# Attention after a gated layer: keys turned in 32x32 blocks, a rotary table per unit, normalisation after the value product, and weight groups loaded ahead

## What was changed

Cached keys: four transfers bring each 32-row page with its blocks of 32 features stacked on the partitions (pieces of 128 bytes), and VectorE turns each 32x32 block in SBUF; ScalarE and GpSimd make the halves from there. The probabilities stay unnormalised; VectorE takes the reciprocals of the four sums at once, they go to DRAM and come back spread over all partitions, ScalarE lays them out by head, and VectorE multiplies the output in PSUM. The rotary table is written to DRAM once and read back for each unit. GpSimd takes over the cosine products, the sum and the low halves of cached keys, and half of the low halves of new weights; ScalarE takes the key's scaling. The stage has four slots, so a head's Wqkv is loaded half a head ahead. The value products and the output start on the high half. In the first layer, groups 1 to 3 of the quantised weight go where the rotary table lay and are loaded before the group ahead is finished; the last down weights are issued ahead of Wqkv.

```diff
-        rope_tab = keep("rope_tab", [P, 4, B, D])
...
+        rope_tab = l0_sb("rope_tab", [P, 4, B, D])
         key_i = e_sb[:, 1, :].bitcast(I32)
         tb_raw = prep[0:PAIR, 8, :]
+        spare = rope_tab[:, :, :, :].rearrange("p k b d -> p (k b d)").rearrange("p (r n) -> p r n", n=HID)
...
-        stage = l1_sb("stage", [P, 2, QKV])
+        stage = l1_sb("stage", [P, C, QKV])
...
+        rope = l1_sb("rope", [P, 2, 4, D])
+        k_raw = l1_sb("k_raw", [P, L])
+        v_raw = l1_sb("v_raw", [P, LC, D])
...
+        total = l1_sb("total", [P, 2, REP])
+        inv = l1_sb("inv", [P, 2, REP])
+        k_turned = l1_sb("k_turned", [P, L])
+        inv_row = l1_sb("inv_row", [P, QW])
+        inv_wide = q_sin
...
+        def group_row(g, n):
+            return prep[:, n, :] if g == 0 else spare[:, 3 * (g % 2) + n, :]
...
+                    sp.dma_start(rope_dram, rope_tab[:, :, :, :]).then_inc(S["rope_in"], 16)
+                elif g == 1:
+                    sp.wait_ge(S["rope_in"], 16)
+                    sp.wait_ge(S["leaf_step"], 1)
                 else:
-                    sp.wait_ge(S["w2_ready"], g)
-                load(prep[:, 0, :], ins["W2T"][:, g, :], S["w2_in"])
-                load(prep[:, 1, :], scale_dram[0, g, :].partition_broadcast(P), S["w2_in"])
-                load(prep[:, 2, :], scale_dram[1, g, :].partition_broadcast(P), S["w2_in"])
+                    sp.wait_ge(S["leaf_step"], 2 * g - 1)
+                load(group_row(g, 0), ins["W2T"][:, g, :], S["w2_in"])
+                load(group_row(g, 1), scale_dram[0, g, :].partition_broadcast(P), S["w2_in"])
+                load(group_row(g, 2), scale_dram[1, g, :].partition_broadcast(P), S["w2_in"])
...
+                if q in (17, 20):
+                    store_group(q // 3 - 5)
+                if q in (16, 19, 21):
+                    load_group(q // 3 - 4)
                 copy_keys(2 if q < FC else 5)
-                if q in (16, 19, 21):
-                    store_group(q // 3 - 5)
-                    load_group(q // 3 - 4)
-            copy_keys(3)
+            copy_keys(5)
...
-                sp.dma_start(k_raw[:, :, :], of_head(k_pages, u)).then_inc(k_load, 16)
+                pages = k_pages[u.seq, :, :, :].rearrange("(i r) h d -> r i (h d)", r=PSIZE)
+                for j in range(D // PSIZE):
+                    sp.dma_start(k_raw[j * PSIZE:(j + 1) * PSIZE, :].rearrange("r (i c) -> r i c", c=PSIZE),
+                                 pages[:, :, bass.ds(u.head * D + j * PSIZE, PSIZE)]).then_inc(k_load, 16)
...
+            def load_rope(u):
+                if u.k >= 1:
+                    sp.wait_ge(S["qsin"], (u + -1).count(3, 1))
+                sp.dma_start(rope[:, u.k % 2, :, :], rope_dram[:, :, u.seq, :]).then_inc(S["rope_in"], 16)
             first = Unit(0)
+            store_group(2)
             for n in range(3, FC):
-                if n == 3:
+                load_wd(CH + n)
+                if n == 4:
                     sp.wait_ge(S["gate_up"], 4 * FC)
-                    load_wqkv(first, 0)
-                    load_wqkv(first, 1)
+                    for c in range(C):
+                        load_wqkv(first, c)
                     load_k(first)
-                load_wd(CH + n)
                 if n == 5:
+                    load_v(first)
+                    sp.wait_ge(S["rope_in"], 16)
+                    load_rope(first)
+                if n == 6:
                     store_group(3)
-                    for c in (2, 3):
-                        sp.wait_ge(S["wqkv_l"], c - 1)
-                        load_wqkv(first, c)
-                    load_v(first)
...
+            def load_next_in(u):
+                if 0 <= u.k < UNITS - B and u.seq == HALF:
+                    sp.wait_ge(S["wo_l"], REP + 2 * u.head)
+                    if u.head:
+                        sp.wait_ge(S["w_low_pool"], 4 * u.head)
+                    for c in range(C):
+                        load_wqkv(u + HALF, c)
+            def load_next_out(u):
                 if u.new_head():
...
+                    sp.wait_ge(S["w_low_pool"], 4 * u.head - 2)
+                    sp.wait_ge(S["wqkv_l"], C + 2 * u.head)
+                    for h in range(REP):
+                        load_wo(u, h)
+            def put_inv(u):
+                if u.exists():
+                    sp.wait_ge(S["inverted"], u.count(1, 1))
+                    sp.dma_start(inv_dram[u.k % 2], inv[:, u.k % 2, :]).then_inc(S["inv_put"], 16)
+            def spread_inv(u):
+                if u.exists():
+                    sp.wait_ge(S["inv_put"], u.count(16, 16))
+                    sp.dma_start(inv_row[:, :], inv_dram[u.k % 2].rearrange("t h -> (t h)").partition_broadcast(P)
+                                 ).then_inc(S["inv_in"], 16)
             def step(u):
-                load_out(u + -3, 3)
-                load_out(u + -1, 0)
-                if u.exists() and (u.k > 0):
-                    load_k(u)
-                load_in(u + 4, 0)
-                load_out(u + -1, 1)
-                if (u + -1).exists() and (u.k > 1):
+                put_inv(u + -2)
+                if (u + -1).exists() and u.k > 1:
                     load_v(u + -1)
-                load_in(u + 1, 2)
-                load_in(u + 1, 3)
-                load_in(u + 4, 1)
-                load_out(u + -1, 2)
+                load_next_out(u)
+                spread_inv(u + -2)
+                if (u + 1).exists():
+                    load_rope(u + 1)
+                    load_k(u + 1)
+                load_next_in(u)
                 if u.k < B - 1:
-                    copy_keys(8)
+                    copy_keys(9)
...
+            def low_w(u, c):
+                if u.new_head():
+                    pool.wait_ge(S["wqkv_h"], u.heads(C, c + 1))
+                    pool.tensor_tensor(wl[:, c, :], stage[:, c, :], wh[:, c, :].bitcast(F32), ALU.subtract
+                                       ).then_inc(S["w_low_pool"], 1)
...
+                tab = rope[:, u.k % 2, :, :]
+                pool.wait_ge(S["rope_in"], u.count(16, 32))
                 pool.wait_ge(S["q_copied"], u.count(1, 1))
...
                 for s in range(2):
                     pool.tensor_tensor(
                         dst[:, :, s, :], src[:, :, 1 - s, :],
-                        rope_tab[:, 1, b, s * 64:(s + 1) * 64].unsqueeze(1).to_broadcast([P, REP, 64]),
+                        tab[:, 1, s * 64:(s + 1) * 64].unsqueeze(1).to_broadcast([P, REP, 64]),
                         ALU.mult).then_inc(S["qsin"], 1)
-                pool.wait_ge(S["qsin"], u.count(2, 2))
-                pool.wait_ge(S["qcos"], u.count(1, 1))
+                if u.back(1):
+                    pool.wait_ge(S["qT"], u.count(1, 0))
+                pool.tensor_tensor(q_cos[:, :].rearrange("p (h d) -> p h d", h=REP),
+                                   q_sb[:, :].rearrange("p (h d) -> p h d", h=REP),
+                                   tab[:, 0, :].unsqueeze(1).to_broadcast([P, REP, D]),
+                                   ALU.mult).then_inc(S["qsin"], 1)
+                pool.wait_ge(S["qsin"], u.count(3, 3))
                 pool.tensor_tensor(q_cos[:, :], q_cos[:, :], q_sin[:, :], ALU.add).then_inc(S["qrope"], 1)
                 pool.wait_ge(S["k_copied"], u.count(1, 1))
...
                     pool.wait_ge(S["ksum"], u.count(1, 0))
                 for s in range(2):
                     pool.tensor_tensor(k_sin[:, s * 64:(s + 1) * 64], k_sb[:, (1 - s) * 64:(2 - s) * 64],
-                                       rope_tab[:, 3, b, s * 64:(s + 1) * 64], ALU.mult).then_inc(S["ksin"], 1)
-                if u.k < B - 1:
-                    copy_values(4)
+                                       tab[:, 3, s * 64:(s + 1) * 64], ALU.mult).then_inc(S["ksin"], 1)
+                if u.back(1):
+                    pool.wait_ge(S["knT"], u.count(1, 0))
+                pool.tensor_tensor(k_cos[:, :], k_sb[:, :], tab[:, 2, :], ALU.mult).then_inc(S["ksin"], 1)
+                pool.wait_ge(S["ksin"], u.count(3, 3))
+                pool.tensor_tensor(k_cos[:, :], k_cos[:, :], k_sin[:, :], ALU.add).then_inc(S["ksum"], 1)
                 pool.wait_ge(S["k_var"], u.count(1, 1))
                 if u.back(2):
                     pool.wait_ge(S["krope"], u.count(1, -1))
                 pool.tensor_tensor(rstd[:, u.k % 2, REP:REP + 1], var[:, u.k % 2, REP:REP + 1], half_neg[:, 0:1],
                                    ALU.pow).then_inc(S["k_pow"], 1)
+                pool.wait_ge(S["kch"], u.count(1, 1))
+                pool.tensor_tensor(kTl[:, u.k % 2, 0:L], k_turned[:, :], kTh[:, u.k % 2, 0:L].bitcast(F32), ALU.subtract
+                                   ).then_inc(S["kcl"], 1)
+                if u.k < B - 1:
+                    copy_values(3)
+                for c in range(2):
+                    low_w(u + 1, c)
+                for h in range(2, REP):
+                    low_wo(u + -2, h)
...
```

(213 more changed lines are left out.)

170 lines of the change are left out of this document (60 added, 110 removed).

## The program it belongs to

```python
x = x + L0(x)   # SiLU-gated MLP, 512 -> 1376 -> 512, with a rank-16 adapter per sequence
x = x + L1(x)   # attention, below
x = x + L2(x)   # linear; its weight is quantised by scale and codebook, plus a low-rank delta
x = x + L3(x)   # linear, one 512 x 512 weight per sequence

# L1: 32 query heads, 8 key/value heads, D = 128; 512 cached keys in 16 pages of 32, and 128 new ones
q = rope(rmsnorm(x @ Wq.T) , pos); k = rope(rmsnorm(x @ Wk.T), pos); v = x @ Wv.T
k_all = concat([k_cache[block_table], k]); v_all = concat([v_cache[block_table], v])
scores = where(valid, q @ k_all.T / sqrt(D), -1e30)
o = softmax(scores) @ v_all
y = o @ Wo.T

# L2
normalized = (weight + lora_delta) / scale
w_eff = codebook[searchsorted(thresholds, normalized)] * scale + lora_delta   # straight-through form
```

## Where the time went without the edit

| what | value |
|---|---|
| median of 3 runs | 1467.12 us (1466.37 to 1467.58) |
| the profiled execution's own time | 1467.91 us |
| its span in the profile | 1466.3 us |
| busy over the span: TensorE, VectorE, ScalarE, GpSimd | 96%, 78%, 68%, 34% |
| busy in 500 to 600 us (attention): the same | 99.7, 85.5, 75.0, 37.6 us of 100 |
| TensorE busy in 150 to 175 us, granted clock | 21.7 us, 0.86 |
| in 225 to 250 us | 19.2 us, 1.00 |
| in 275 to 300 us (first units of attention) | 16.3 us, 0.73 |
| in 1400 to 1466 us (last two layers) | 57.6 us, 0.95 |

### One profiled run, no edit

The page is one execution under the profiler, slowest core; times in us unless marked ns, Lnnn a source line. Parts: engine busy times, 40 slices in busy tenths (PEclk is TensorE's granted clock), DMA queues, the critical chain, the costliest instruction groups (busy, mean ns, idle before and its releaser), DMA issues.

```text
span 1466.3 us, 26921 instructions
## 1 busy us (share of the span) xinstructions
PE 1409.2 (96%) x8068; PEld 1220.0 (83%) x8068; DVE 1147.8 (78%) x2779; ACT 996.6 (68%) x1986; POOL 505.0 (34%) x688
## 2 busy tenths in 40 slices
PE   7899998699999999999999999999999999999888
PEld 5788776588888888888888888888888888888767
DVE  4787576477888788888887888888888888888656
ACT  5666554466777777777767777777677777776643
POOL 5322221344434333333343333333433333334200
PEclk9999999899999999999999999999999999999889
DMA  7677766234312121112111211112112112111224
GB/s 192 225 224 260 225 183 196 83 105 142 104 37 62 46 59 52 55 33 66 44 51 34 68 44 55 46 46 62 41 51 65 52 33 70 44 30 30 101 80 150
DMA packets 102852, 130.01 MB, mean 89 GB/s; under 512 B 11973, under 2 KB 78150, under 8 KB 97334
## 3 DMA queue, kind: packets, MB, share of 16 engines
q1 hardware_dynamic: 97184, 108.70, 24.1%
q0 software_dynamic: 5376, 19.60, 4.7%
q10 hardware_dynamic: 150, 0.01, 0.0%
HBM read 125.11 MB, written 36.72 MB: 110 GB/s over the span
## 4 chain that ended last, share of the span: by engine, by line
PE 85%; DVE 6%; issue 2%; DMA 2%; ACT 2%; POOL 1%; SPq 1%; POOLq 0%; ACTq 0%; DVEq 0%
PE proj_ps L1278 18%; PE sc L1318 15%; PE o_ps L1355 14%; PE proj_ps L1376 12%; PE ring L1337 9%; PE sc L1089 5%; PE o_ps L1089 3%; PE proj_ps L1089 3%; PE ring L1391 2%; PE ring L1403 2%; DMA prep<-scale_dram 2%; DVE pTl L1840 1%; PE ring L1111 1%; PE ring L1174 1%; SPq L327 1%
## 5 line engine op out<-in xcount | busy, mean ns | idle before, releaser
L1840 DVE TENSOR_TENSOR pTl<-ring,pTh 128x512 fp32r<-128x512 f32 x320 | 215.2, 689 | 81.7 <-ACT pTh L914 76.7
L896 ACT ACTIVATE p_sb<-p_sb,bias,rstd 128x640 f32<-128x640 f32 x256 | 235.9, 922 | 44.0 <-DVE bias L1816 44.0
L648 POOL TENSOR_TENSOR rstd<-var,half_neg 128x4 f32<-128x4 f32 x64 | 86.1, 1345 | 493.9 <-DVE var L1877 493.9
L914 ACT ACTIVATE pTh<-ring 128x512 fp32r<-128x512 f32 x320 | 184.5, 599 | 55.5 <-PE ring L1337 54.7
L1806 DVE CUSTOM_DVE_ANT_0 p_sb<-sc,mask 128x640 f32<-128x640 f32 x256 | 209.4, 818 | 2.5 <-PE sc L1318 2.1
L1337 PE MATMUL ring<-ident,p_sb 128*128 128x128 f32 x1280 | 184.0, 275 | 5.1 <-DVE p_sb L1832 3.0
L1337 PEld LDWEIGHTS ring<-ident,p_sb 128*128 128x128 f32 x1280 | 154.9, 142 | 32.6 <-DVE p_sb L1832 3.7
L1278 PE MATMUL proj_ps<-wh,xh 128*128 128x512 f32 (+1 forms) x512 | 179.3, 350 | 0.7 <-ACT q_sb L941 0.7
L1278 PE MATMUL proj_ps<-wl,xh 128*128 128x512 f32 (+1 forms) x512 | 172.5, 337 | 0.0
L1278 PE MATMUL proj_ps<-wh,xl 128*128 128x512 f32 (+1 forms) x512 | 172.4, 337 | 0.0
L1318 PE MATMUL sc<-kTh,qTh 128*128 128x320 f32 x512 | 164.2, 321 | 2.5 <-DVE kTl L1941 2.5
(11 more groups left out here) (243 smaller groups left out, 3698.8 us busy)
## 6 DMA issues: line engine op xcount, KB each, us to landing
k_pages<-in_k_cache SPq DMA_DIRECT2D x128, 128.0 KB, 3.2
v_pages<-in_v_cache POOLq DMA_DIRECT2D x128, 128.0 KB, 3.2
k_raw<-k_pages SPq DMA_DIRECT2D x64, 256.0 KB, 3.0
v_raw<-v_pages SPq DMA_DIRECT2D x64, 256.0 KB, 2.9
stage<-in_Wqkv SPq DMA_DIRECT2D x32, 384.0 KB, 3.6
w_raw<-in_WguT SPq DMA_DIRECT2D x19, 512.0 KB, 4.7
stage<-in_WoT SPq DMA_DIRECT2D x32, 256.0 KB, 3.4
w_raw<-in_W3T SPq DMA_DIRECT2D x8, 1024.0 KB, 4.8
```

The source lines that it names most:

```text
L896: act_e.activation(p_sb[:, p_slot(u, h), :], p_sb[:, p_slot(u, h), :], ACT.Exp, bias=bias[:, h:h + 1], scale=rstd[:, u.k % 2, h:h + 1], ac ...
L914: act_e.activation(pTh[:, c, :], ring[c % 2][:, :], ACT.Copy).then_inc(S["pth"], 1)
L1840: v.tensor_tensor(pTl[:, c, :], ring[c % 2][:, :], pTh[:, c, :].bitcast(F32), ALU.subtract).then_inc(S["ptl"], 1)
```

## On the chip

The edit saved 1.1% of the run time.

| what | before | changed kernel |
|---|---|---|
| median, same series | 1466.74 us (1464.53 to 1467.58, 4 runs) | 1450.68 us (1443.86 to 1452.70, 4 runs) |
| ratio to before | | 0.9885, 95% interval 0.9849 to 0.9921 |
| profiled execution: own time, span | 1467.91 us, 1466.3 us | 1452.40 us, 1450.5 us |

The changed kernel is 16 us faster, where 36 were forecast, and its time lies 1.7 us above the upper bound of the range.

A forecast was written before the change was run, and what follows sets the result against it. The prediction took TensorE to bound the kernel in attention, one unit repeating every 17.20 us. Sum: 1467 - 28 (transposes) - 4 (weight stages) - 9 (first layer) + 5 (pipeline filling) = 1431 us, between 1418 and 1449.

The forecast's parts named there:

- The transposes, -28 us on the path: Attention: four transposes of cached keys, 0.44 us per unit, leave TensorE; 64 x 0.44 = 28.2 us saved, all on the path.
- Two transfers of about 3 us, covered by the unit: Attention: the reciprocals' way through DRAM is two transfers of about 3 us, covered by a unit's transposes and value products.
- The strongest way to the other side: Attention: key pieces, table reloads and reciprocals share one queue, GpSimd works longer; 0.6 us wait per unit, 1475 us; slower 0.05.
- Weight stages loaded earlier, -4 us: Change of head in attention: weight stages are loaded earlier, saving 4 us over seven heads.
- The first layer, -9 us: First layer: VectorE's 12.8 us wait for quantised weight groups and a 5.9 us down-weight wait; 9 us counted as saved.
- Filling the pipeline, +5 us: First attention units: key's scaling already waits 14.8 us for GpSimd, whose chain grows some 2 us a unit; 5 us lost.

## Looking back

### Why the prediction named the gain and missed its size

The forecast was 1431 us, between 1418 and 1449; 1450.68 us were measured, and the gain was 16 us and not 36. **The main cause of the gain** is the one named: four transposes of cached keys left TensorE, which is busy without a break in steady attention, and a unit fell from 17.20 to 16.76 us, worth 28 us over 64 units. With four transposes put back the unit took 17.18 us and the kernel 1471.92 us, 7.4 us more than the kernel before of the same series (1464.55): without this saving, all the rest of the change together was a loss. **The main cause of the shortfall** is SyncE, the engine that issues most transfers. In the steps in which it still copies cache pages it issues nine of them in 10.5 to 11.0 us, sends the reciprocals only behind them, and units that should take 16.76 us took up to 21.84. With page numbers known (the block table is not read), and the traffic unchanged, the same units took 16.75 or 16.76 us each and the kernel 1438.94 us.

Of some 20 us that the trace falls short of the forecast, 9 lie in the units that still copy pages and 5.7 in the units behind the first of a head, both SyncE's order of issue; 7.2 in the first units of seven heads, and 4 more that were to be won there; 6.6 in the first layer. Some 12 us came the other way, in the first three units and at the end, and the prediction named neither as a saving: without this luck the miss would have been 32 us.

Point by point:

- **The transposes, -28 us on the path: right.** VectorE, ScalarE and GpSimd kept their slack in steady units (busy 51, 51 and 42 us of 70, where TensorE was busy all 70); turning the keys took 0.70 us and GpSimd's work 10 us a unit, as estimated.
- **"Two transfers of about 3 us, covered by the unit": this step failed.** The prediction weighed landing times (3.3 and 4.1 us where shown), and never the time of the engine that issues. A step of SyncE now had nine page copies instead of eight, four key transfers instead of one, a table, and two transfers of reciprocals with a wait between them. That made 19 us of issuing and waiting in a unit of 16.8. From unit 3 to 8 the kernel lost 7.8 us against before, where the prediction charged nothing; without the reading of page numbers these units took 10.8 us less. The strongest way to the other side did name the shared queue, but put it down to small pieces of keys and spread it over every unit. Only the page-copying units and those at a change of head showed it. The small size of the pieces had no part in it; that there are four transfers in place of one did: SyncE spent 2.9 us of the step on issuing them.
- **Weight stages loaded earlier, -4 us: wrong in sign.** The loads were not what the change of head waited for. The projection waits for VectorE's low halves of two blocks, which the change put behind a masked maximum and beside a GpSimd subtraction: 1.48 us a head over the rule, where it was 0.45. And the transfer that spreads the reciprocals stood behind four WoT loads, which cost up to 1.9 us in the next unit. Spreading them first brought all of these next units to 16.76 us; with the low halves taken earlier as well, the first unit of a head took 17.1 in place of 18.23. Over units 8 to 63 the two gave 12.4 us.
- **The first layer, -9 us: about a quarter of it.** Unit 0 began 2.4 us earlier, with a scatter of 5 us between five traces of the same code (261.0 to 266.0 us). The wait for the loads, 12.8 us, went, but the next group's first stage overwrites the row that the store of the group ahead still reads, and VectorE waited 13.2 us for that store. The wait stands in both kernels, in VectorE's weight program (in the changed one, `dve.wait_ge(S["put"], PUT_SCALES + 16 * g)`). With a row of its own for each group, unit 0 began at 254.9 us, and the kernel took 1442.47 us.
- **Filling the pipeline, +5 us: wrong in sign.** The kernel's first three units were 3.5 us shorter. I read the 14.8 us that the key's scaling waited for GpSimd as a sign that more work there would hurt, and overlooked that the diff moves GpSimd's issuing of value pages behind the key's reciprocal root. This move alone, in the kernel before, won 13.6 us (1453.98 us), 10.3 of them in the first eight units. GpSimd's chain did grow: from unit 0's query copy to the end of the key's root it took 9.3 us before, 5.35 with the move alone and 6.8 in the changed kernel, so 1.5 us more work behind 4 us won. Most of what the move could give was lost again: units 0 to 8 took 131.4 us with it alone, 146.1 in the changed kernel and 133.3 with page numbers known, so that SyncE held most of it.
- **The end: 5.1 us won, none forecast.** A likely reason, not shown: probabilities go to TensorE without waiting for their normalisation, which in the last units nothing covers; the output waits for the reciprocals' way instead. I have no run for this alone. With only the value copies moved in the kernel before, and the end unchanged, the stage from unit 63 on took 106.7 us where the trace of before has 109.3; so some 2.7 of the 5.1 us may be scatter.

Each of three moves (page numbers known; low halves and reciprocals earlier; a row for each group) brought the median down by 8 to 12 us from 1450.68 (the second in another series, whose kernel before was 2.2 us faster). They were not tried together, and whether they add up stays open.

### What to carry to other kernels

Add up an issuing engine's program for each unit as you do for TensorE: the number of its transfers times the time of one issue, register reads and waits included. A transfer that is short from issue to landing is late all the same when its instruction stands behind ten others. When a wait is removed, look in the same lines for the next wait on the same buffer, the store behind the load for one; and where instructions are moved rather than added, price the move: here one such move, made alone, won 13.6 us where the whole change won 16.

### What the hardware showed that I had not expected

- A page copy whose page number is read from SBUF into a register took SyncE 1.17 to 1.22 us (10.53 and 10.97 us for nine); with a known page 0.62 to 0.64 us (5.57 and 5.80 us for nine). So a page number read costs about 0.55 to 0.58 us of the engine, its load, the arithmetic on registers and the waits between them. The Trainium skill, "DMA: Bandwidth & Descriptors", section "Latency and other measured facts", gives about 600 ns as the floor of a `tensor_load`; here the load itself took SyncE 0.27 us, so the measurement lies under that floor.
- VectorE's subtraction of 128x768 with both inputs in SBUF took 0.95 us alone. Of two in a row that met GpSimd's subtraction of 128x512 at a change of head, the first, begun just ahead of it, still took 0.95 us, and the second, begun 1.2 us before GpSimd's ended, took 2.04; GpSimd's took 2.03 us in place of 1.29. The Trainium skill, "GPSIMD Engine Reference", section "Key points", says that GpSimd shares its SBUF interfaces with VectorE, with contention where a VectorE instruction has two SBUF inputs; the trace agrees. In the kernel before VectorE's subtraction never met GpSimd's and took 0.95 us at each change of head.
- About 154,000 more packets than before, 145,000 of them under 512 bytes (from the profile pages of the two kernels), left the steady unit bound by TensorE alone, busy 70.0 of 70 us, at 16.75 to 16.76 us a unit.
